# A decoder layer on one core: a prologue written out per engine, and a new order of the work of a step

## The chip, the cores and the metric

One Trainium2 chip, one of its cores. The time is the device time of one execution of the program, in microseconds. Engines: TensorE (PE, with its weight loads PEld), VectorE (DVE), ScalarE (ACT), GpSimd (POOL) and SyncE (SP), which issues most of the loads.

## The reference

A pre-norm decoder layer on x, 32 batches of 112 tokens of width 256, with a context of 375 rows per batch, all float32:

```python
x = x + self_attn(layernorm(x))              # 16 interleaved heads' projections, rotation, one causal softmax over D = 256
x = x + cross_attn(ctx, ctx, layernorm(x))   # softmax(q k^T / 16) v, with Wq, Wk, Wv, Wo and biases
x = x + moe(layernorm(x))                    # router over 8 experts, top 1; y = (x W_e^T + b_e) * prob
```

## The kernel before, in words

Two batches form a pair (G = 2), and there are NP = 16 pairs. The work is a software pipeline over steps s = -3 to 17, written once per engine as `step(s, k, half)`. Steps 2 to 11 are a hardware loop of two steps a turn, the others are unrolled; `live(p)` leaves out what does not exist for a pair (L260). In step s an engine works on

- pair s + 3: statistics of the first norm (`first_norm`, DVE L781), its small powers on GpSimd (`powers(.., 0, ..)`, L1080 on),
- pair s + 2: `first_transposes` (PE L337), products of queries and keys (L345), rotation (DVE L799, GpSimd L1099), values (`first_v`, L354),
- pair s + 1: first attention: `first_scores` (L367), the masked minimum (`first_min`, L806), the exponential p (ACT L706), its transposes (L376), `first_y` (L383), `first_residual` (DVE L820, tile x1), the norm of it (h2, ACT L626), `cross_transposes` (L390),
- pair s: cross attention, with Wq and Wk folded into `wqk` and Wv and Wo into `wvo`: `cross_queries` (L399) in two groups c, evacuated by ACT L686 to `qt`; `cross_scores` (L411) for g = 0, 1; minimum (`cross_min`, DVE L834), exponential xp (ACT L720), transposes (L423), `cross_z` (L429), `cross_out` (L440),
- pair s - 1: second residual (`cross_residual`, L843), norm, router logits (`router_bias`, L857), `route` (L870),
- pair s - 2: `routing` (exponential of `dif`, ACT L692), `ranks` (PE L447), row numbers (`route_rows`, L887, `route_row` with tile `pos`, L899), and the scatter of rows to a scratch in memory, sorted by expert (GpSimd L1121).

Every engine runs its own list in order, so the order in `step` is the order of the work. The eight PSUM banks are shared: bank 0 holds both kinds of transposes (`ps_T`) and the second group of cross queries, bank 5 the first group, a half of the values and of z, banks 6 and 7 the cross scores, the transposed probabilities and the outputs.

Before step 0 the weights are folded: `router_mean`, `router_values`, `fold_weights(0)` and `router_out` in step -2, `fold_weights(1)` and `fold_biases` in step -1 (PE L589 to L601). TensorE first runs 20 matmuls on a constant (L538).

After pair 13's scatter, VectorE makes the first table of tiles (`early_turns`, step 15). A tile is 128 rows of one expert: SyncE loads its rows, ACT norms (eh) and evacuates the transposes (ehT, L670), TensorE multiplies by the expert's weights, VectorE adds bias and residual (ey, eo), GpSimd scatters the rows to the output (L1136). There are 5 turns of 7 tiles; the first turn is interleaved with steps 16 and 17, and the last tables (`other_turns`) come behind step 17 on VectorE.

## Time and profile before

| what | value |
|---|---|
| median of 3 runs | 335.97 us (332.06 to 336.87) |
| the profiled execution | 336.32 us, its span 334.5 us |
| TensorE busy | 302.1 us (90%), weight loads 256.0 (77%) |
| VectorE, ScalarE, GpSimd busy | 214.4 (64%), 182.4 (55%), 199.5 (60%) |
| queries of step 0, of step 1 | at 32.04 us, at 46.77 us |
| first expert tile's norm | at 269.97 us |

Busy times are averages over stages with different limits: the prologue to 32 us, the steps to some 269 us, the tiles to the end. Times inside the profile are counted from the start of the span.

### The profile page before, as it was taken

The numbers are of one execution on the slowest core, as the hardware profiler recorded it, in microseconds if no ns is written. First come the engines' busy times: TensorE is split into PE (matmuls) and PEld (weight loads), VectorE is DVE, ScalarE is ACT, GpSimd is POOL, SyncE is SP. The second block draws the span as 40 slices with busy tenths as digits, with TensorE's granted clock in tenths as the row PEclk, the third lists the DMA queues.
The fourth block names the chain that finished last, engine by engine and source line by source line (L and its number), as shares of the span: only waits on it lengthen the run. The fifth ranks groups of instructions, "written<-read, shape, count | busy, mean of one in ns | idle before, by whom it ended". The sixth has DMA issues, their size and how long they took to land.

```text
span 334.5 us, 7387 instructions
## 1 busy us (share of the span) xinstructions
PE 302.1 (90%) x1850; PEld 256.0 (77%) x1851; DVE 214.4 (64%) x802; ACT 182.4 (55%) x577; POOL 199.5 (60%) x383
## 2 busy tenths in 40 slices
PE   8877999999999999999999999999998778698960
PEld 8866898797979788897979798887967556576750
DVE  1433557685777677685767677685663658667770
ACT  2345566656565565656565665656554356376630
POOL 2409083676667585766667585766743437667772
PEclk9979999999999999999999999999999989699995
DMA  7906394534425152534435251524330145467620
GB/s 220 383 20 257 110 401 179 188 80 168 149 116 208 61 187 55 186 77 164 134 127 195 70 198 55 186 78 167 109 126 9 31 115 167 134 187 209 200 89 16
DMA packets 16149, 48.61 MB, mean 145 GB/s; under 512 B 2567, under 2 KB 10759, under 8 KB 13824
## 3 DMA queue, kind: packets, MB, share of 16 engines
q1 hardware_dynamic: 12480, 39.15, 34.8%
q0 software_dynamic: 3504, 8.96, 8.0%
q10 hardware_dynamic: 144, 0.26, 0.2%
q8 instruction: 8, 0.13, 0.2%
q14 instruction: 13, 0.11, 0.1%
HBM read 39.40 MB, written 9.38 MB: 146 GB/s over the span
## 4 chain that ended last, share of the span: by engine, by line
PE 51%; DVE 18%; issue 11%; POOL 7%; ACT 6%; DMA 3%; POOLq 1%; DVEq 1%; ACTq 1%; SPq 0%
PE bank L419 11%; PE bank L521 8%; PE bank L436 6%; PE bank L351 4%; PE bank L387 4%; DVE st L770 4%; PE bank L342 3%; POOL rs L1089 3%; PE bank L444 3%; PE bank L363 3%; ACT qt L686 3%; DVE x L826 2%; PE bank L512 2%; DVE ey L983 2%; ACT h L626 2%
## 5 line engine op out<-in xcount | busy, mean ns | idle before, releaser
L1086 POOL TENSOR_SCALAR ve<-mv 112x2 f32<-112x2 f32 x48 | 10.8, 225 | 73.3 <-DVE mv L778 72.6
L1121 POOL DMA_INDIRECT routed_rows<-rowx,pos x32 | 32.2, 1007 | 24.4 <-DVE pos L903 16.4
L436 PEld LDWEIGHTS bank<-xpT,cx 128*128 128x128 f32 x384 | 45.2, 192 | 0.6 <-DVE x L826 0.3
L419 PE MATMUL bank<-cx,qt 128*112 128x375 f32 x128 | 45.6, 479 | 0.0
L436 PE MATMUL bank<-xpT,cx 128*128 128x112 f32 x384 | 45.4, 275 | 0.2
L1136 POOL DMA_INDIRECT out<-eo,eid x35 | 34.4, 984 | 13.9 <-issue 7.3
L521 PE MATMUL bank<-wexp,ehT 128*128 x140 | 40.1, 414 | 0.8 <-ACT ehT L670 0.7
L444 PE MATMUL bank<-wvo,zT 128*112 128x264 f32 x128 | 31.2, 387 | 0.4 <-ACT zT L633 0.4
L351 PE MATMUL bank<-h1T,wself 128*128 128x224 f32 x128 | 30.3, 363 | 0.4 <-ACT h1T L633 0.4
L849 DVE SCALAR_TENSOR_TENSOR rowx<-bank,rix,x1b 112x264 f32<-112x264 f32 x32 | 14.3, 488 | 24.1 <-PE bank L444 18.5
L837 DVE TENSOR_REDUCE mnx<-bank 112x1 f32<-112x375 f32 x32 | 17.4, 547 | 19.0 <-PE bank L419 16.2
L521 PEld LDWEIGHTS bank<-wexp,ehT 128*128 128x128 f32 x140 | 26.3, 209 | 4.2 <-issue 1.7
L626 ACT ACTIVATE h<-xs,nm,rs 112x256 f32<-112x256 f32 x32 | 17.6, 599 | 21.6 <-POOL nm L1091 21.6
L407 PE MATMUL bank<-h2T,wqk 128*128 128x224 f32 x128 | 26.9, 353 | 1.3 <-ACT h2T L633 1.3
L419 PEld LDWEIGHTS bank<-cx,qt 128*112 128x112 f32 x128 | 20.5, 179 | 9.2 <-ACT qt L686 0.2
L720 ACT ACTIVATE xp<-bank,mnx 112x375 f32<-112x375 f32 x32 | 18.3, 573 | 15.9 <-DVE mnx L837 15.7
L407 PEld LDWEIGHTS bank<-h2T,wqk 128*128 128x128 f32 x128 | 24.1, 190 | 2.7 <-issue 1.5
L633 ACT ACTIVATE zT<-bank 128x224 f32<-128x224 f32 x32 | 11.1, 347 | 26.4 <-PE bank L436 26.4
L444 PEld LDWEIGHTS bank<-wvo,zT 128*112 128x112 f32 x128 | 21.3, 177 | 5.0 <-ACT zT L633 0.6
L661 ACT ACTIVATE eh<-er_rows 128x256 f32<-128x256 f32 x35 | 20.7, 596 | 8.0 <-DMA er_rows<-routed_rows 7.1
L1089 POOL TENSOR_TENSOR rs<-ve,mhalf 112x2 f32<-112x2 f32 x32 | 22.8, 714 | 2.7
L1107 POOL TENSOR_TENSOR x1b<-x,bvo 112x264 f32<-112x264 f32 x32 | 23.2, 745 | 1.0 <-issue 0.9
(146 smaller groups left out, 705.0 us busy)
## 6 DMA issues: line engine op xcount, KB each, us to landing
cx<-in_ctxs SPq DMA_DIRECT2D x16, 1518.0 KB, 6.3
er_rows<-routed_rows SPq DMA_DIRECT2D x35, 130.0 KB, 2.4
xs<-in_x SPq DMA_DIRECT2D x16, 224.0 KB, 2.7
wexp<-in_w_expert SPq DMA_DIRECT2D x1, 2048.0 KB, 8.8
routed_rows<-padt POOLq DMA_DIRECT2D x2, 520.0 KB, 4.8
bexp<-in_b_expert SPq DMA_DIRECT2D x1, 1024.0 KB, 10.8
wfold<-in_w_fold SPq DMA_DIRECT2D x1, 768.0 KB, 8.5
cst<-in_consts SPq DMA_DIRECT2D x1, 724.0 KB, 5.9
```

The costliest lines, as they stand in the source:

```text
L351: m = pe.matmul(ps[:, c], wself[:, n, c], h1T[:, c].rearrange("p g t -> p (g t)"), start=True, stop=True)
L407: m = pe.matmul(ps_qt[c].rearrange("p g t -> p (g t)"), wqk[:, n, c * P:(c + 1) * P], h2T[:, n].rearrange("p g t -> p (g t)"), start=(n == ...
L419: m = pe.matmul(ps_xs[g], qt[:, c, g], cx[:, slot, g, NAT + c * S:NAT + (c + 1) * S], start=(c == 0), stop=(c == HALF - 1))
L436: m = pe.matmul(ps_z[c][:, g], cx[:, slot, g, n * D + c * P:n * D + (c + 1) * P], xpT[:, g, n], start=(n == 0), stop=(n == ST - 1))
L444: m = pe.matmul(ps_o[g], zT[:, c, g], wvo[:, c], start=(c == 0), stop=(c == HALF - 1))
L521: m = pe.matmul(ps_tile[k][:, D:2 * D], ehT[:, k, c], wexp[:, bass.ds(starts[k] + c * D, D)], start=(c == 0), stop=(c == HALF - 1))
L626: a = act.activation(dst[:, g], src(g), ACT.Identity, bias=nm[n, slot][:, g:g + 1], scale=rs[n, slot][:, g:g + 1])
L661: act.activation(eh[:, k], er_rows[:, k, 0:D], ACT.Identity, bias=er_rows[:, k, C_SHIFT:C_SHIFT + 1], scale=er_rows[:, k, C_RSTD:C_RSTD + ...
L1089: pool.tensor_tensor(rs[n, slot][:, :], ve[n][:, :], mhalf[0:T, :], ALU.pow).then_inc(g_pow[n], 1)
L1107: a = pool.tensor_tensor(x1b[:, slot, g], x1[:, slot, g], bvo[:, :], ALU.add)
L1121: pool.indirect_dma_start(out=scratch, out_offset=bass.IndirectOffsetOnAxis(ap=pos[:, slot, g:g + 1].bitcast(U32), axis=0), in_=row[:, slo ...
L1136: pool.indirect_dma_start(out=out_rows, out_offset=bass.IndirectOffsetOnAxis(ap=eid[:, k:k + 1], axis=0), in_=eo[:, k], in_offset=None, bo ...
```

## The change

- The steps start at s = 0. What steps -3 to -1 did is written out on each engine, ahead of the steps, in an order of its own: statistics, norm and transposes of pair 1 come before the folds; the last fold, the biases and the values of pair 1 come after the value product of pair 0.
- The loads: `wval` and `wfold` are issued by ScalarE behind `wself`; the cosine and sine tables hold one copy per token and are broadcast when read; the tables of tile numbers go to one row `tabs` with a load of its own; the bias table shrinks to 6 columns, with `bout` (one row, broadcast over tokens) beside it.
- TensorE's step: `cross_scores` for both g stand behind the first scores, `first_transposes` behind the transposes of the first probabilities, and one group of cross transposes ahead of `first_y`. The cross queries and scores take c = 1 first.
- ScalarE's step: queries evacuated first, then the norm of pair s + 2; the first exponential, one cross exponential, the two evacuations, the other cross exponential; `routing` moves from pair s - 2 at the head to pair s - 1 at the end of the step.
- VectorE's step: row numbers whole ahead of the cross minima, `norm_means(s - 1, 2)` behind them, `router_bias` behind the rotations.
- GpSimd's step: `powers(s + 2, 0)` at the head in place of `powers(s + 3, 0)` at the end, the scatter ahead of the router's powers, `with_bias` behind the powers of pair s + 1.

```diff
-            for s in range(-3, 2):
+            for s in range(0, 2):
                 step(s, s % 2, s // 2)
...
             def cross_queries(p):
-                if live(p + 1):
-                    wait(pe, a_v, p + 2)
-                for c in range(HALF):
+                for c in (1, 0):
+                    if c == 0 and live(p + 1):
+                        wait(pe, a_v, p + 2)
...
+                if live(s):
+                    cross_scores(s, k, half, 0)
+                    cross_scores(s, k, half, 1)
+                if live(s + 1):
+                    first_probs_T(s + 1)
                 if live(s + 2):
                     first_transposes(s + 2)
                 if live(s):
-                    cross_scores(s, k, half, 0)
-                if live(s + 1):
-                    first_probs_T(s + 1)
-                if live(s):
-                    cross_scores(s, k, half, 1)
+                    cross_probs_T(s, 0)
                 if live(s + 1):
                     first_y(s + 1)
...
+            router_mean()
+            pe.wait_ge(l_ident, 16)
+            first_transposes(0)
+            router_values()
+            pe.wait_ge(a_self, 1)
+            first_product(0, 0)
+            first_product(0, 1)
+            pe.wait_ge(a_vr, 1)
+            first_v(0)
+            first_transposes(1)
+            pe.wait_ge(l_fold, 16)
+            fold_weights(0)
+            first_scores(0)
+            first_product(1, 0)
+            first_product(1, 1)
+            router_out()
+            first_probs_T(0)
+            first_y(0)
+            pe.wait_ge(a_fold, 1)
+            pe.wait_ge(a_wor, 1)
+            fold_weights(1)
+            fold_biases()
+            first_v(1)
+            cross_transposes(0)
             steps(pe, step)
...
 @@ ScalarE's step
-                    for n in range(3):
+                    for n in range(4):
                         tile(0, n)
...
+                if live(s - 1):
+                    routing(s - 1)
                 if isinstance(s, int) and s == NP:
                     tile(0, 4)
                     tile(0, 5)
...
 @@ VectorE's prologue and step
+            first_norm(0, 0, 16)
+            norm_means(0, 0)
+            centred_router()
+            dve.wait_ge(d_mv[0], 1)
+            first_norm(1, 1, 16)
+            norm_means(1, 0)
+            own_constants()
...
-                if live(s - 1):
-                    router_bias(s - 1, 1 - k)
-                if live(s - 2) and not (isinstance(s, int) and s == NP):
                     route_row(s - 2, k)
                 if live(s):
                     cross_min(s, 0)
-                    cross_min(s, 1)
...
 @@ GpSimd's step
+                if live(s + 2):
+                    powers(s + 2, 0, k)
+                if isinstance(s, int) and s == NP:
+                    powers(s - 1, 2, 1 - k)
+                if live(s - 2):
+                    scatter(s - 2, k, 16 + (half - 1) * 16 * G)
+                if live(s - 1) and not (isinstance(s, int) and s == NP):
+                    powers(s - 1, 2, 1 - k)
+                if live(s + 1):
+                    powers(s + 1, 1, 1 - k)
```

TensorE in a step of the middle (step 12), from the first scores (`qr`, `kr`) to the second half of the products of pair s + 2 (`wself`). Before:

```order
L373 MATMUL bank<-kr,qr 112x112 x4
L342 MATMUL bank<-cst,h 128x112 x4
L419 MATMUL bank<-cx,qt 112x375 x2
L380 MATMUL bank<-cst,p 112x112 x2
L419 MATMUL bank<-cx,qt 112x375 x2
L387 MATMUL bank<-v,p1T 112x264 x2
L426 MATMUL bank<-cst,xp 128x112 x3
L351 MATMUL bank<-h1T,wself 128x224 x2
```

Now:

```order
L378 MATMUL bank<-kr,qr 112x112 x4
L424 MATMUL bank<-cx,qt 112x375 x4
L385 MATMUL bank<-cst,p 112x112 x2
L347 MATMUL bank<-cst,h 128x112 x4
L431 MATMUL bank<-cst,xp 128x112 x3
L392 MATMUL bank<-v,p1T 112x264 x2
L356 MATMUL bank<-h1T,wself 128x224 x2
```

The four transposes of h moved from ahead of all cross scores to behind them, and the first transposes of xp from behind the value product (`v`, `p1T`) to ahead of it.

VectorE in the same step, from the row numbers (`rk`, `pos`) on; `mnx` is the cross minimum, `lg` the router's logits, `ri` and `rix` the reciprocals of the two softmax sums. Before:

```order
L897 TENSOR_TENSOR rk<-rk,oh 112x16
L860 SCALAR_TENSOR_TENSOR lg<-rowx,wrt 112x8 x2
L903 TENSOR_REDUCE pos<-rk 112x2
L837 TENSOR_REDUCE mnx<-bank 112x1 x2
```

Now:

```order
L925 TENSOR_TENSOR rk<-rk,oh 112x16
L931 TENSOR_REDUCE pos<-rk 112x2
L865 TENSOR_REDUCE mnx<-bank 112x1
L846 RECIPROCAL ri<-sum 112x2
L865 TENSOR_REDUCE mnx<-bank 112x1
L804 BN_AGGR mv<-st 112x2 x2
L854 SCALAR_TENSOR_TENSOR x<-bank,ri,xs 112x264 x2
```

The logits left this place (they stand behind the four rotations now), the first reciprocal came between the minima, and the router's means (`mv`) behind them.

ScalarE in steps 16 and 17, at the tiles; `er` is the exponential of `routing`, `eh` and `ehT` a tile's norm and evacuation. Before:

```order
L661 ACTIVATE eh<-er_rows 128x256
L670 ACTIVATE ehT<-bank 128x256
L661 ACTIVATE eh<-er_rows 128x256
L670 ACTIVATE ehT<-bank 128x256
L661 ACTIVATE eh<-er_rows 128x256
L670 ACTIVATE ehT<-bank 128x256
L661 ACTIVATE eh<-er_rows 128x256
L670 ACTIVATE ehT<-bank 128x256
L692 ACTIVATE er,sr<-dif 112x8 x2
```

Now:

```order
L673 ACTIVATE eh<-er_rows 128x256
L682 ACTIVATE ehT<-bank 128x256
L673 ACTIVATE eh<-er_rows 128x256
L682 ACTIVATE ehT<-bank 128x256
L718 ACTIVATE er,sr<-dif 112x8 x2
L673 ACTIVATE eh<-er_rows 128x256
L682 ACTIVATE ehT<-bank 128x256
L673 ACTIVATE eh<-er_rows 128x256
L682 ACTIVATE ehT<-bank 128x256
```

`er` of pair 15 stood behind six tiles and now stands behind four, ahead of the evacuations of tiles 4 and 5.

## Rows read from the trace of the kernel before

**Rows 1.** Timeline of TensorE, one step; columns: start, us, engine, line, operation, idle before.
```profile
108.26 1.02 PE L373 MATMUL bank<-kr,qr 128*112 128x112 f32 x8
109.47 0.70 PE L342 MATMUL bank<-cst,h 112*128 112x112 f32 x4 [0.19 <-ACT qt L686]
110.01 1.43 PE L419 MATMUL bank<-cx,qt 128*112 128x375 f32 x4
...
112.74 1.05 PE L387 MATMUL bank<-v,p1T 112*112 112x264 f32 x4
...
119.39 0.55 PE L396 MATMUL bank<-cst,h 112*128 112x112 f32 x4
...
121.56 1.68 PE L407 MATMUL bank<-h2T,wqk 128*128 128x224 f32 x8
```

**Rows 2.** Timeline of the other engines in the same step.
```profile
111.05 0.16 DVE L903 TENSOR_REDUCE pos<-rk 112x2 int32<-112x16 f32 x1
111.48 0.55 DVE L837 TENSOR_REDUCE mnx<-bank 112x1 f32<-112x375 f32 x1 [0.26 <-PE bank L419]
...
113.52 0.95 POOL L1121 DMA_INDIRECT routed_rows<-rowx,pos  x1 [0.30 <-issue]
113.88 0.89 DVE L826 SCALAR_TENSOR_TENSOR x<-bank,ri,xs 112x264 f32<-112x264 f32 x2 [0.33 <-DVE ri L818]
...
117.84 1.09 ACT L626 ACTIVATE h<-x,nm,rs 112x256 f32<-112x256 f32 x2 [0.21 <-POOL nm L1091]
```

**Rows 3.** Timeline of TensorE and ScalarE in steps 14 and 15.
```profile
244.09 1.02 PE L373 MATMUL bank<-kr,qr 128*112 128x112 f32 x8
244.95 1.43 PE L419 MATMUL bank<-cx,qt 128*112 128x375 f32 x4
...
261.94 0.57 ACT L720 ACTIVATE xp<-bank,mnx 112x375 f32<-112x375 f32 x1 [2.55 <-DVE mnx L837]
...
262.66 1.06 PE L426 MATMUL bank<-cst,xp 112*128 112x112 f32 x6 [1.30 <-ACT xp L720]
```

**Rows 4.** Windows: stretch, length, each engine's busy time, granted clock, DMA share, GB/s.
```profile
20.00:22.00 2.00, 1.70 (x4) 1.34 (x5) 0.00 (x0) 0.16 (x1) 0.00 (x0) 0.53 0.03 8
22.00:24.00 2.00, 2.00 (x8) 1.79 (x8) 1.47 (x4) 0.00 (x0) 0.00 (x0) 0.62 0.00 0
...
106.51:121.56 15.05, 14.86 (x98) 12.82 (x97) 10.89 (x41) 9.19 (x31) 10.07 (x21) 1.00 0.39 132
```

**Rows 5.** The prologue: two rows of the timeline, then the chain that ended last.
```profile
13.81 0.74 DVE L770 BATCH_NORM_STATS2 st<-xs 112x6 f32<-112x256 f32 x2
...
18.60 0.73 PE L342 MATMUL bank<-cst,h 112*128 112x112 f32 x4 [1.39 <-ACT h L626]
...
14.57 0.79 PE bank L488 x8
...
20.30 2.07 PE bank L387 x4
...
24.52 1.78 PE bank L464 x8
...
28.07 0.32 PE bank L502 x4
...
29.15 1.22 PE bank L363 x8
...
32.04 1.75 PE bank L407 x8
```

**Rows 6.** Timeline of VectorE and ScalarE at the turn to the tiles.
```profile
265.93 0.22 DVE L942 TENSOR_SCALAR tab_row<-off,w 1x16 int32<-1x16 f32 x1
...
281.28 0.17 DVE L891 TENSOR_TENSOR rk<-bank,base 112x16 f32<-112x16 f32 x1
...
277.24 0.38 ACT L670 ACTIVATE ehT<-bank 128x256 f32<-128x256 f32 x1 [0.34 <-PE bank L512]
...
279.86 0.21 ACT L692 ACTIVATE er<-dif 112x8 f32<-112x8 f32 x1 [1.16 <-DVE dif L874]
```

More of the change, by code:

```diff
@@ L722, in step @@
[L722 to L728 removed]
+                if live(s + 1):
+                    first_probs(s + 1)
+                if live(s):
+                    cross_probs(s, 0)
+                if live(s + 1):
+                    evacuate(p1T[:, :, :], ps_pT, pe_pT, s + 2, pe_y, s + 1, a_pT)
@@ L1040, in step @@
                     rotate(s + 2, 1)
+                if isinstance(s, int) and s == NP:
+                    dve.wait_ge(d_tab, EARLY_TURNS)
+                    dve.wait_ge(l_bexp, 16)
+                    starts.extend(table(tab_b, 0, mybir.EngineType.DVE, (E - 1) * D))
+                    for n in range(4):
+                        tile(0, n, 16, starts)
                 if live(s - 1):
+                    router_bias(s - 1, 1 - k)
                     router_max(s - 1)
```

323 lines of the change are left out of this document (163 added, 160 removed).

## The prediction

> **What bounds the kernel now.** I read the page first: TensorE is busy for 90% of the span at nearly full granted clock, the other engines for 55 to 64%. Then the timeline of one step in the middle. The same step repeats for every pair of batches: from the queries at 106.51 to the next at 121.56 are 15.05 us [rows 1, 4]. In this step TensorE has only one printed idle place, 0.19 us ahead of the first transposes, put down to ScalarE's evacuation of the queries [rows 1]. The reader is to see there that the real hole is larger than printed: from the start of the first scores to the start of what follows are 109.47 - 108.26 = 1.21 us, while in step 14, where the cross scores follow directly and nothing waits, the same scores take 244.95 - 244.09 = 0.86 us [rows 1, 3]. So 0.35 us of a step is waiting. Everything else in the step lies back to back: the time of the middle is the sum of TensorE's work, and a shift of any other engine's work is worth nothing there unless TensorE waits for it. Then the two ends: the prologue, where TensorE reaches the queries of step 0 only at 32.04 us [rows 5], and the turn to the expert tiles, where four engines hand work to one another.
>
> **Term 1, the prologue: -3.6 us.** It removes no arithmetic, only order; the loads it shrinks (constants from 724 to about 300 KB, bias table from 357 KB to 3 KB plus a broadcast row) come sooner or as before, and the weight folds already started when they landed or later, so I give the loads no gain of their own. The new order puts the second pair's statistics ahead of all but the router's centring. In the old order those statistics start at 13.81 and the second transposes at 18.60, 4.8 us later, of which 0.2 was ScalarE being busy [rows 5]. In the new one the centring waits for two small matmuls behind the warm-up, so the statistics start at about 9.6 and the transposes at 9.6 + 4.6 = 14.2. From there TensorE's list is nearly solid: transposes 0.4, first fold 1.8 (the same size as the second, [rows 5]), first scores 0.86 [rows 3], the two products of pair 1 about 1.5, router_out 0.8 [rows 5]: 19.6. Two small transposes 0.2 and a wait for their evacuation of about 0.6: 20.4. The value product 1.05 less overlap, 0.9 [rows 1]: 21.3. Second fold 1.8: 23.1. The biases, from the end of the second fold at 26.30 to 28.39, 2.1: 25.2 [rows 5]. From the values of pair 1 to the queries the old trace needs 32.04 - 29.15 = 2.9 [rows 5]: 28.1; the norm of pair 0 now lands on ScalarE in that stretch, and I add 0.3. Queries at 28.4 in place of 32.04: 3.6 us. Both ends: if TensorE also waits 1 to 2 us for a load or an order of queues I have not seen, 2; if nothing waits, 4.8.
>
> What sits in that stretch now: the value product of pair 0 took 2.07 us [rows 5] against 1.05 in the middle [rows 1], and the granted clock was 0.53 and 0.62 from 20 to 24 us [rows 4], so TensorE was on its lower level of 1.2 GHz for most of it, after two stretches with holes. I count the new order at 2.4 GHz, because its longest hole up to that point is 1 us. If the clock falls again, the products cost about 2 us more, which is in the lower end above.
>
> The Trainium skill ("TensorE: Matmul & The Clock Gate", section "What's actually happening") says that the default state is throttled and that activity releases it; by that a prologue with its holes closed stays fast, and the sum is the one above. Taken the other way, with the holes merely moved to 25 to 28 us ahead of step 0, its rule would put the first microseconds of step 0 on the lower level and give 2 us back; the trace of before agrees in that its fall comes after holes, and shows no case of the other kind.
>
> **Term 2, the middle: -0.2 us in each of 13 steps, -2.6 us.** The first transposes wrote the bank of the second query group and so waited for its evacuation. Now the cross scores come there, the group in that bank is computed and evacuated first, and the second evacuation has 0.23 + 0.86 + 0.6 us of other work above it. The 0.35 us go. What is late next: (a) the transposes of the first cross probabilities. Count from the start of the first scores. The cross scores start at 0.86, VectorE can take the minimum 1.47 later (110.01 to 111.48, [rows 1, 2]), at 2.33; but the row numbers now stand whole ahead of it. `pos` started at 2.79 [rows 2] behind the router bias of 0.3, so now at 2.5, and the minimum at 2.7. It takes 0.55 [rows 2], the exponential starts at about 3.3, and in step 15 the transposes followed 0.72 us behind its start (261.94 to 262.66, [rows 3]): 4.05. TensorE is there at 0.86 + 2 x 1.3 + 0.2 + 0.54 = 4.2. No wait. (b) The probabilities' evacuation now queues behind that exponential on ScalarE; the value product could start at about 4.5, and TensorE would start it at 4.4: 0.1. (c) The second transposes wait for the norm of x: in the old step the norm h starts at 117.84, needs 1.09, and TensorE wants it at 119.39 [rows 1, 2], 0.4 us of slack, of which x being some 0.1 later and TensorE 0.3 earlier leave nothing. So 0.35 less 0.15: 0.2. Ends: 0.35 if (b) and (c) fall out well, -0.1 (a loss) if the four small waits add. On GpSimd the scatter now stands ahead of the two small norms and the bias addition behind them; its list is about 12 of 14.8 us, and VectorE's router bias moves behind the rotations, in front of 1.6 us of routing that ends about when the next residual is ready. Both are covered by the 15 us of TensorE, with a few tenths to spare (GpSimd and VectorE are busy for 10.1 and 10.9 us of the old step, issue times left out, [rows 4]).
>
> Steps 0 and 14 are chains through all engines, not TensorE's sum: I give them 0 together (step 14 has its value product 0.2 later and no hole to close).
>
> **Term 3, the turn to the tiles: -0.65 + 2.3 us.** In step 15 the row numbers and the cross minima no longer stand behind the router bias, which waited for GpSimd. So the scatter of pair 13 goes out some 1.5 us earlier, and the early table, whose row starts come at 265.93 [rows 6] and then become the last thing the row loads wait for, some 0.4; as the old start was set by the scatter, the first tile starts 0.65 earlier. Against it: ScalarE's `routing(15)` moves from step 17 to the end of step 16, ahead of its tiles 4 and 5. It waits for `dif`, which VectorE makes only after tile 3. The old trace has the evacuation of tile 4 at 277.24 and `er` at 279.86 [rows 6], so tile 4 is now evacuated at 279.86 + 0.4 + 0.6 = 280.9, 3.6 us later. TensorE runs tiles 4 and 5 behind that (2 x 1.1) and then the ranks of pair 15: about 283.4. VectorE's `rk`, at 281.28 before [rows 6], comes at about 283.6, 2.3 us later, and behind it stand the last tables, tiles 5 and 6, and on GpSimd the last scatter with 31 row scatters behind it, one behind the other to the end. So the end moves by the full 2.3. Ends: 0.5, if the holes that GpSimd has later absorb it; 4, if TensorE's clock falls once more.
>
> **Sum.** -3.6 - 2.6 - 0.65 + 2.3 = -4.55 us against the profiled execution's own 336.32 us: 331.8 us. That execution is 0.35 above the median of the three (335.97), within their spread, so I leave it. A measurement of this kernel tells about 2% from no change, 6.7 us: 329.25 to 342.7.
>
> **The rivals.**
> B, the middle gives its whole hole and the turn costs little: 13 x 0.35 = 4.55, the prologue 4.3, the turn +0.3: 336.32 - 8.6 = 327.8. For it: the waits (b) and (c) are tenths, at the edge of what the rows resolve; the three engines have 25 to 45% free. Against: `er` must wait for `dif` by the program's text. Chance 0.27.
> C, the prologue's gain is lost to the clock or a load, the rest as forecast: 336.32 - 1.2 - 2.6 + 1.65 = 334.2. For it: the rows at 0.53 and 0.62. Against: the holes in the new list are shorter. Chance 0.11.
> D, the hole is only moved (the change does not do what it says in the middle): TensorE waits for the probabilities instead, 0 per step: 336.32 - 3.6 + 1.65 = 334.4. For it: (b) and (c) both on ScalarE, in order. Against: 4.2 against 4.05 in (a). Chance 0.12.
> E, slower: GpSimd's list becomes the loop. From `pos` at 111.05 the second scatter ends at 114.47, 3.4 us [rows 2]; a small norm takes about 1.6 of the 3.96 us from x to h [rows 2], and there are two of them; then h 1.1, and 7.5 from the second transposes at 119.39 through queries and scores to the next `pos` at some 126.1: with 0.4 between the engines some 15.6 us if they all stood in one line, and 14 if the router's norm is done before x is ready. If the router's norm stands whole in front of the norm of x, TensorE waits 1.1 us more in each step, and 13 of them give 336.32 - 4.55 + 14.3 = 346. The whole turns slower than before once the wait is more than 0.35 us a step above my count. Against: by my count GpSimd is free 0.5 us before the statistics of x come. Chance 0.08.
> The forecast keeps 0.42; its own spread is 329.5 to 334.
>
> **How the numbers follow.** The likeliest is 331.8. Low end: 326, which takes in B and most of its spread. High end: 336.5, which takes in C and D; E is left out, with half of what lies below 326: some 0.15 together. Faster by over 2% means below 329.25: most of B and a tail of the forecast, 0.31. Slower by over 2%: E alone, 0.07. The rest, 0.62.
>
> **What would show it.** In the timeline after: queries of step 0 at 28.4 (27.2 to 30); queries to queries 14.85 in the middle, with no wait on the evacuation of the queries and small ones ahead of the value product or the second transposes; ScalarE idle ahead of `er` while tile 4 stands behind it, and VectorE's `rk` of pair 15 some 3 us or more behind the end of tile 3. Wrong it would be if a step takes 15.05 or more, if the granted clock falls between 14 and 30 us, or if the last part, from the first tile to the end, is not longer than before.

## The result and the profile after

The changed kernel takes 341.4 us (median of 4 runs, 340.42 to 342.92), the kernel before in the same job 335.38 us: a ratio of 1.0198, 95% interval [1.011, 1.0285]. It is slower, by about 2%. The forecast was 331.8 us with a range of 326 to 336.5: the time lies outside. Some executions of every kernel here take over 1.5% longer than its fastest; the ratios leave them out, the medians do not.

The profiled execution took 340.42 us, its span is 338.6 us against 334.5. From the starts of the cross queries of each step in TensorE's timeline (the row that closes [rows 1]) the 4.1 us split up as follows; a step runs from its queries to the next. (The medians differ by 6.0 us: the execution profiled of the kernel before, 336.32 us, is above its median, that of the changed kernel below. So one execution each says more of the steps, which repeat, than of the two ends.)

| stretch | before | after | difference | forecast |
|---|---|---|---|---|
| to the queries of step 0 | 32.04 | 27.77 | -4.27 | -3.6 |
| steps 0 and 1 | 29.07 | 28.70 | -0.37 | 0 and one step's -0.2 |
| steps 2 to 13 | 12 x 15.10 | 12 x 15.73 | +7.47 | 12 x -0.2 |
| queries of step 14 to the end | 92.16 | 93.43 | +1.27 | +1.65 |

The two ends came out about as forecast. Nearly the whole miss lies in the middle, where a step should have got 0.2 us shorter and got 0.62 us longer. There the steps last 16.00 and 15.53 us in turn.

The busy times of the page say on which engine to look: VectorE went from 214.4 to 241.8 us with the same number of instructions, the others stayed.

```profile
PE 301.7 (89%) x1850; PEld 255.0 (75%) x1851; DVE 241.8 (71%) x802; ACT 182.6 (54%) x577; POOL 199.3 (59%) x383
```

The lines of the page's chain have VectorE at 22% and name `lg`, the router logits, among the costliest steps:

```profile
PE 56%; DVE 22%; issue 10%; DMA 4%; ACT 3%; POOL 2%; DVEq 1%; SPq 1%; POOLq 1%; ACTq 0%
PE bank L424 12%; PE bank L527 7%; PE bank L441 6%; PE bank L449 5%; PE bank L412 5%; DVE lg L888 4%; PE bank L356 4%; DVE st L796 3%; PE bank L392 3%; PE bank L378 3%; PE bank L368 2%; PE bank L347 2%; DMA xs<-in_x 2%; DVE x L854 2%; PE bank L431 2%
```

One line of the groups by tile gives the size (minimum, median and maximum of one instruction in ns), here of the changed kernel:

```profile
L888 DVE SCALAR_TENSOR_TENSOR lg<-rowx,wrt x32: 194/500/2029, 53.2 to 281.8; 112x8 f32<-112x8 f32 x32
```

and the same line of the kernel before:

```profile
L860 DVE SCALAR_TENSOR_TENSOR lg<-rowx,wrt x32: 217/222/229, 50.7 to 279.2; 112x8 f32<-112x8 f32 x32
```

An instruction on eight numbers a row takes up to 2.03 us. What runs beside it is in the timeline of VectorE in step 5 and of GpSimd at the same time (start, duration in us):

```profile
112.11 0.89 DVE L854 SCALAR_TENSOR_TENSOR x<-bank,ri,xs 112x264 f32<-112x264 f32 x2 [1.55 <-issue]
...
115.71 0.61 DVE L831 TENSOR_TENSOR tk<-bank,cst 128x448 f32<-128x448 f32 x1
116.24 2.44 DVE L888 SCALAR_TENSOR_TENSOR lg<-rowx,wrt 112x8 f32<-112x8 f32 x2
118.71 0.17 DVE L896 TENSOR_REDUCE mxr<-lg 112x2 f32<-112x16 f32 x1
118.92 0.39 DVE L902 TENSOR_TENSOR dif<-lg,mxr 112x16 f32<-112x16 f32 x1
119.34 0.58 DVE L906 SCALAR_TENSOR_TENSOR key<-dif,cst 112x16 f32<-112x16 f32 x1
...
121.97 0.89 DVE L877 SCALAR_TENSOR_TENSOR rowx<-bank,rix,x1b 112x264 f32<-112x264 f32 x2 [0.49 <-issue]
...
115.97 1.45 POOL L1157 TENSOR_TENSOR x1b<-x,bvo 112x264 f32<-112x264 f32 x2
117.38 1.27 POOL L1149 TENSOR_TENSOR qr<-tq 128x224 f32<-128x224 f32 x2
118.62 1.27 POOL L1149 TENSOR_TENSOR kr<-tk 128x224 f32<-128x224 f32 x2
```

The reader is to see three things. The pair of logits begins 0.27 us behind the start of GpSimd's `x1b` and ends at 118.68, within 0.03 us of the end of `qr` (117.38 + 1.27 = 118.65): it was kept waiting beside the additions. Next, `dif` and `key` are long as well. Last, `rowx`, the second residual, which heads VectorE's step, starts at 121.97, and TensorE's cross scores wait for it:

```profile
107.04 2.77 PE L424 MATMUL bank<-cx,qt 128*112 128x375 f32 x8 [0.33 <-issue]
...
110.90 1.11 PE L392 MATMUL bank<-v,p1T 112*112 112x264 f32 x4
...
119.48 1.68 PE L412 MATMUL bank<-h2T,wqk 128*128 128x224 f32 x8
...
123.19 1.51 PE L424 MATMUL bank<-cx,qt 128*112 128x375 f32 x4 [0.94 <-DVE rowx L877]
```

So the loop of the changed kernel is: cross scores to the end of the value product and the first residual, 112.11 - 107.04 = 5.07; VectorE's list from there to `rowx`, 121.97 - 112.11 = 9.86; `rowx` to the cross scores, 123.19 - 121.97 = 1.22; together 16.15 us. The scores write the banks that the second residual reads, so in both orders TensorE can't start them before `rowx` is done. In the old order the first transposes stood ahead of the scores, which began at 110.01 [rows 1], 3.13 us behind the start of `rowx`, and VectorE itself was idle for 1.13 us ahead of it:

```profile
106.88 0.89 DVE L849 SCALAR_TENSOR_TENSOR rowx<-bank,rix,x1b 112x264 f32<-112x264 f32 x2 [1.13 <-issue]
```

Both reserves, 1.9 us behind `rowx` and 1.1 ahead of it, are used up in the changed kernel.

### The profile page after: what moved, and what is told of

It is laid out like the page before. It is cut to its first block, busy times and chain, and to the rows that moved or that the text cites. A ratio compares the mean times of both kernels' runs of the same rounds, so it can differ in the third digit from the quotient of the medians.

```text
span 338.6 us, 7376 instructions
## 1 busy us (share of the span) xinstructions
PE 301.7 (89%) x1850; PEld 255.0 (75%) x1851; DVE 241.8 (71%) x802; ACT 182.6 (54%) x577; POOL 199.3 (59%) x383
## 4 chain that ended last, share of the span: by engine, by line
PE 56%; DVE 22%; issue 10%; DMA 4%; ACT 3%; POOL 2%; DVEq 1%; SPq 1%; POOLq 1%; ACTq 0%
PE bank L424 12%; PE bank L527 7%; PE bank L441 6%; PE bank L449 5%; PE bank L412 5%; DVE lg L888 4%; PE bank L356 4%; DVE st L796 3%; PE bank L392 3%; PE bank L378 3%; PE bank L368 2%; PE bank L347 2%; DMA xs<-in_x 2%; DVE x L854 2%; PE bank L431 2%
## 5 line engine op out<-in xcount | busy, mean ns | idle before, releaser
L424 PE MATMUL bank<-cx,qt 128*112 128x375 f32 x128 | 44.0, 486 | 6.6 <-DVE rowx L877 4.5
L527 PE MATMUL bank<-wexp,ehT 128*128 x140 | 39.1, 406 | 4.0 <-ACT ehT L682 4.0
L424 PEld LDWEIGHTS bank<-cx,qt 128*112 128x112 f32 x128 | 21.3, 176 | 22.0 <-issue 8.6
L888 DVE SCALAR_TENSOR_TENSOR lg<-rowx,wrt 112x8 f32<-112x8 f32 x32 | 32.8, 1065 | 0.0
L527 PEld LDWEIGHTS bank<-wexp,ehT 128*128 128x128 f32 x140 | 25.6, 203 | 7.4 <-issue 5.0
L854 DVE SCALAR_TENSOR_TENSOR x<-bank,ri,xs 112x264 f32<-112x264 f32 x32 | 14.3, 488 | 22.5 <-issue 19.9
L356 PE MATMUL bank<-h1T,wself 128*128 128x224 f32 x128 | 29.4, 355 | 0.4 <-ACT h1T L645 0.4
L449 PEld LDWEIGHTS bank<-wvo,zT 128*112 128x112 f32 x128 | 21.3, 177 | 5.0 <-ACT zT L645 0.6
L356 PEld LDWEIGHTS bank<-h1T,wself 128*128 128x128 f32 x128 | 23.0, 190 | 1.5 <-issue 0.4
L733 ACT ACTIVATE qt<-bank,bqk 128x224 f32<-128x224 f32 x32 | 14.3, 448 | 17.0 <-PE bank L412 17.0
```

Source lines behind the costliest of these rows:

```text
L356: m = pe.matmul(ps[:, c], wself[:, n, c], h1T[:, c].rearrange("p g t -> p (g t)"), start=True, stop=True)
L424: m = pe.matmul(ps_xs[g], qt[:, c, g], cx[:, slot, g, NAT + c * S:NAT + (c + 1) * S], start=(c == 1), stop=(c == 0))
L449: m = pe.matmul(ps_o[g], zT[:, c, g], wvo[:, c], start=(c == 0), stop=(c == HALF - 1))
L527: m = pe.matmul(ps_tile[k][:, D:2 * D], ehT[:, k, c], wexp[:, bass.ds(starts[k] + c * D, D)], start=(c == 0), stop=(c == HALF - 1))
L854: a = dve.scalar_tensor_tensor(out=x1[:, slot, g], in0=ps_y[g], scalar=ri1[:, g:g + 1], in1=xs[:, slot, g], op0=ALU.mult, op1=ALU.add)
L888: a = dve.scalar_tensor_tensor(out=lg[:, g], in0=rowx[:, slot, g, 0:E], scalar=row[:, slot, g, C_RSTD:C_RSTD + 1], in1=wrt[0:T, (2 * HALF ...
```

## The experiments

Theory: VectorE's instructions with two SBUF inputs are kept out while GpSimd adds, and with the cross scores now close behind the second residual VectorE's lateness reaches TensorE. Rival: the step is longer for the new order itself (the rivals D and E of the prediction). The steps below are means over steps 2 to 13 of the profiled execution; "rest" is the span less the start of the queries of step 0. That start differs from run to run by more than a us among kernels with the same prologue, so the rest is the steadier number; it is that of one execution all the same. The ratios are to the kernel before in the same job (335.38 us for the rows down to "prologue alone", 335.59 for the four from "logits and routing" to "GpSimd with one input", 336.12 for the last four), so medians of different jobs are compared through them.

| run | median us (runs) | ratio to before, 95% | first queries | step | rest |
|---|---|---|---|---|---|
| before | 335.38 | 1 | 32.04 | 15.10 | 302.5 |
| after | 341.4 (4) | 1.0198 [1.011, 1.0285] | 27.77 | 15.73 | 310.8 |
| logits before rotations | 335.91 (10) | 1.0029 [0.9987, 1.0071] | 27.61 | 15.29 | 306.7 |
| old kernel, logits behind | 346.77 (4) | 1.0365 [1.0277, 1.0452] | 31.68 | 16.14 | 312.8 |
| routing back | 338.24 (10) | 1.0102 [1.0068, 1.0137] | 28.03 | 15.73 | 307.8 |
| prologue alone | 334.37 (10) | 1.0004 [0.9956, 1.0052] | 28.14 | 15.21 | 303.7 |
| logits and routing | 334.73 (10) | 1.0016 [0.9978, 1.0054] | 28.79 | 15.30 | 303.4 |
| all routing early | 327.49 (4) | 0.9791 [0.9709, 0.9874] | 29.31 | 14.66 | 296.0 |
| VectorE unrolled | 340.65 (4) | 1.0154 [1.0046, 1.0263] | 31.43 | 15.53 | 310.0 |
| GpSimd with one input | 331.62 (10) | 0.9915 [0.9873, 0.9956] | 28.77 | 14.78 | 299.8 |
| spare pair, one input | 331.21 (4) | 0.9862 [0.9785, 0.9939] | 30.94 | 14.99 | 300.8 |
| spare pair, two inputs | 331.29 (4) | 0.99 [0.9815, 0.9984] | 28.62 | 15.06 | 299.5 |
| early, routing(15) kept | 329.61 (4) | 0.9843 [0.9759, 0.9927] | 28.34 | 14.66 | 298.9 |
| early and unrolled | 326.58 (4) | 0.9733 [0.9643, 0.9823] | 31.03 | 14.62 | 294.9 |

### Logits before the rotations

```diff
                     norm_means(s + 1, 1)
+                if live(s - 1) and not (isinstance(s, int) and s == NP):
+                    router_bias(s - 1, 1 - k)
                 if live(s + 2):
                     rotate(s + 2, 0)
                     rotate(s + 2, 1)
...
-                    router_bias(s - 1, 1 - k)
+                    if isinstance(s, int) and s == NP:
+                        router_bias(s - 1, 1 - k)
                     router_max(s - 1)
                     route(s - 1)
```

> The new kernel, with one move: VectorE's router_bias (tile lg) of steps 1 to 15 stands ahead of the four rotations, where GpSimd is between its small norms, and not behind them, where GpSimd runs its additions x1b, qr and kr. Theory A (in the new place the two small instructions, each with two SBUF tensor inputs, are held up by GpSimd's additions, 2.4 us a step in place of 0.4, and this makes VectorE's list the bound): lg falls from a mean of 1065 ns to 200 to 300 ns, TensorE's wait for rowx goes, the step goes from 15.75 to 14.6 to 15.1 us, the whole 7 to 11 us faster than the new kernel, 330 to 335 us. Rival B (the new order is too long in itself, through the value product, x and GpSimd's list, and lg only fills time that VectorE would wait anyway): lg gets short too, but the step stays at 15.5 us or more and the time within 3 us of the new kernel's 341.4.

5.5 us of the loss went, less than the 7 to 11 expected, and `lg` was back at 221 ns. But the next two-input instruction took its place: `dif`, which in the changed kernel took 346 ns in the mean, took 1529 here, while `mxr`, a reduction of one input that lay under `x1b` as well, took 0.16 us. So it isn't the logits, it is the place, and the kind of instruction.

```profile
114.81 0.16 DVE L896 TENSOR_REDUCE mxr<-lg 112x2 f32<-112x16 f32 x1
115.00 1.80 DVE L902 TENSOR_TENSOR dif<-lg,mxr 112x16 f32<-112x16 f32 x1
...
114.07 1.45 POOL L1160 TENSOR_TENSOR x1b<-x,bvo 112x264 f32<-112x264 f32 x2
115.48 1.28 POOL L1152 TENSOR_TENSOR qr<-tq 128x224 f32<-128x224 f32 x2
```

The steps are 15.55 and 15.09 us in turn: half a microsecond of some other origin is left in every other step.

### The old kernel with its logits behind the rotations

The old kernel, `router_bias` of steps 1 to 15 moved to the head of the `router_max`, `route` list.

```diff
-                if live(s - 1):
+                if isinstance(s, int) and s == NP:
                     router_bias(s - 1, 1 - k)
...
                 if live(s - 1):
+                    if not (isinstance(s, int) and s == NP):
+                        router_bias(s - 1, 1 - k)
                     router_max(s - 1)
                     route(s - 1)
```

> The old kernel, with one move: router_bias of steps 1 to 15 behind the rotations, ahead of router_max, as in the new one. Theory A: there GpSimd runs qr and kr, so lg grows from 223 ns to 800 ns or more each. VectorE of the old kernel has about 1.1 us idle ahead of the second residual, so some of it is hidden: the step 15.1 to 15.8 us, the whole 1 to 8 us slower than the old one. Rival B (the length of lg comes from something else of the new kernel): lg stays near 220 ns and the time within 1 us of the old one's.

This one move makes the kernel before slower by 11.4 us, more than the 8 at most that I expected, while `lg` itself grew by less: from 223 to 501 ns, to 1.05 us for a pair. A step grew by 1.04 us, as much as the pair takes at its new place. My reading: the pair left a place where VectorE was waiting and went into a line in which each waits for the other, here VectorE's statistics of the next x, GpSimd's powers, ScalarE's norm, then its evacuation of the queries, then TensorE's first transposes with the cross scores behind them. The size also says what the rest of the change did: here the pair stands beside `qr` alone, and the 2.44 us of the changed kernel need `x1b` too, which the new order of GpSimd moved to this place.

```profile
111.32 1.09 ACT L626 ACTIVATE h<-xs,nm,rs 112x256 f32<-112x256 f32 x2 [2.54 <-POOL nm L1093]
...
112.32 0.76 ACT L686 ACTIVATE qt<-bank,bqk 128x224 f32<-128x224 f32 x2
...
113.22 0.70 PE L342 MATMUL bank<-cst,h 112*128 112x112 f32 x4 [1.26 <-ACT qt L686]
```

### Routing of pair 15 back in step 17

```diff
                 if isinstance(s, int) and s == NP + 1:
+                    routing(NP - 1)
                     tile(0, 6)
...
-                if live(s - 1):
+                if live(s - 1) and not (isinstance(s, int) and s == NP):
                     routing(s - 1)
```

> The new kernel, with routing(15) on ScalarE back in step 17, ahead of tile 6, where the old one has it. My theory of the turn to the tiles: rk of pair 15 comes 2 to 3 us earlier against the first tile's norm (from 13.9 us behind it to 11.3), and the last part ends 1.2 to 2.3 us earlier: 339 to 340.2 us in place of 341.4. Rival: GpSimd's row scatters are the bound of the last part and have holes enough, so the whole moves by less than 0.7 us.

The steps are those of the changed kernel to 0.01 us; from the queries of step 14 to the end are 90.33 us in place of 93.43: 3.1 us come back (3.2 in the median), for the 1.2 to 2.3 expected. `rk` of pair 15 moved further than I had counted: from 13.87 us behind the first tile's norm (286.30 - 272.43) to 9.76 (282.56 - 272.80), not to 11.3.

### The prologue alone

The new loads and the new prologue, with the step of the kernel before on every engine.

> The new prologue, loads and tables with the old order of a step on all engines (GpSimd's powers of pair 2 are added to the prologue, since the old step makes those of pair s + 3). Theory A, with the gains of the two parts additive: queries of step 0 at 27.6 to 28.2 us in place of 32.04, the step at 15.05 us, the whole 3.5 to 4.8 us faster than the old kernel: 330.6 to 332 us. Rival: the 4.3 us are given back in the first steps (a load or the routing lands late, the clock falls), and the whole is within 2 us of the old one.

The queries of step 0 stand at 28.14, 3.9 us earlier than before, and the span is 2.7 us shorter, but the ratio is 1.0004 [0.9956, 1.0052]: between 1.5 us faster and 1.7 slower. So my expectation of 3.5 to 4.8 us failed and the rival, within 2 us, came true. In the profiled pair 1.8 us of the earlier start are lost again by step 13, most of them in step 0 (15.02 us for 14.57) and in two steps of 15.7 us (3 and 13) among steps of 15.1. The 2.7 us by which the span is shorter are partly the choice of executions: that of before, 336.32 us, lies 1.65 above the median of the 21 that the ratio is taken to (334.67, 331.81 to 336.67), that of this kernel, 333.70, lies 0.5 below its own. The earlier start itself is not such a choice: the old prologue was profiled twice, with the queries at 32.04 and, in the kernel with its logits behind, at 31.68. Where the rest of it goes, the runs do not show; what the new prologue is worth in the time stays open between the two bounds.

### Logits and routing together

The edits of the first and third run.

> The changed kernel with the logits ahead of the rotations and the exponentials of routing(15) back in step 17: the edits of two earlier runs together. Theory (their gains lie in different places, the loop and the turn to the tiles, and add up): 341.4 - 5.5 - 3.2 = 332.7 us, a ratio near 0.992. Rival (both only move VectorE's lateness, so the later of the two stalls swallows the other's gain): 335 to 336, as with the logits alone. In the trace the steps stay at 15.54 and 15.09 in turn, dif stays at 1.5 us.

The rest of the span is 3.3 us shorter than with the logits alone, about as much as the routing gave by itself (3.1). So in the profiled executions the gains add up. In the medians it does not show: 334.73 us is 2 us above the sum of 332.7 and nearer to the rival's 335 to 336, and the ratio is only 0.0013 below that of the logits alone, with intervals that overlap.

### The whole routing list early

```diff
                     norm_means(s + 1, 1)
+                if live(s - 1) and not (isinstance(s, int) and s == NP):
+                    router_bias(s - 1, 1 - k)
+                    router_max(s - 1)
+                    route(s - 1)
                 if live(s + 2):
                     rotate(s + 2, 0)
                     rotate(s + 2, 1)
```

with the old place behind the rotations kept for step 16 alone, and the routing of pair 15 back in step 17.

> The changed kernel with VectorE's whole list of the routing (logits, mxr, dif, key, idx, oh) ahead of the rotations, beside GpSimd's powers instead of its additions, and the exponentials of routing(15) back in step 17. Theory (what costs is a VectorE instruction with two SBUF inputs while GpSimd adds; with none there, lg, dif, key and oh all fall to 0.15 to 0.4 us, VectorE ends each step about 1.5 us earlier, the first result of the next step no longer keeps TensorE's cross scores waiting, and GpSimd's additions don't get later since x1b stands ahead of them): every step 15.05 to 15.1, so 332.7 - 6 x 0.45 = 330 us, ratio 0.984. Rival (the wait at the head of every other step has nothing to do with VectorE being late, but is the loop's own turn): steps stay 15.54 and 15.09 in turn, 332.7. A second rival: the rotations come 1.5 us later, qr and kr with them, and TensorE's first scores wait for kr: steps of 16 us and more, 345.

327.49 us, below even the 330 expected, with steps of 14.66 for the 15.05 that the theory gave. The list is now 1.4 us long in all, and lies beside GpSimd's powers, of which `rs` also reads two SBUF tensors, but of two numbers a row: `oh` under it keeps its 0.17 us. The rotations behind it, which read PSUM and one table in SBUF, keep their 0.61 us under `x1b`:

```profile
111.34 0.34 DVE L889 SCALAR_TENSOR_TENSOR lg<-rowx,wrt 112x8 f32<-112x8 f32 x2
111.72 0.17 DVE L897 TENSOR_REDUCE mxr<-lg 112x2 f32<-112x16 f32 x1
111.92 0.17 DVE L903 TENSOR_TENSOR dif<-lg,mxr 112x16 f32<-112x16 f32 x1
112.13 0.17 DVE L907 SCALAR_TENSOR_TENSOR key<-dif,cst 112x16 f32<-112x16 f32 x1
...
112.54 0.17 DVE L913 TENSOR_TENSOR oh<-cst,idx 112x16 bf16<-112x16 f32 x1
...
114.23 0.61 DVE L832 TENSOR_TENSOR tk<-bank,cst 128x448 f32<-128x448 f32 x1
114.76 0.74 DVE L797 BATCH_NORM_STATS2 st<-xs 112x6 f32<-112x256 f32 x2
...
117.06 0.89 DVE L878 SCALAR_TENSOR_TENSOR rowx<-bank,rix,x1b 112x264 f32<-112x264 f32 x2 [1.13 <-PE bank L449]
...
112.26 0.71 POOL L1144 TENSOR_TENSOR rs<-ve,mhalf 112x2 f32<-112x2 f32 x1
...
113.19 1.45 POOL L1162 TENSOR_TENSOR x1b<-x,bvo 112x264 f32<-112x264 f32 x2
```

VectorE waits for TensorE again (1.13 us ahead of `rowx`), and in the middle TensorE has no printed wait at all. Its window of one step is the cleanest of the case (length, busy time of PE, PEld, DVE, ACT, POOL, granted clock, DMA):

```profile
102.07:116.68 14.61, 14.61 (x98) 12.82 (x97) 10.23 (x41) 9.34 (x31) 10.11 (x22) 1.00 0.41 136
```

Against the 15.05 of [rows 4] that is 0.44 us less: the new order of TensorE's work is worth more than twice the 0.2 us of the forecast, once VectorE is out of the way.

### VectorE's loop written out

The changed kernel; only the loop over pairs of steps on VectorE is unrolled.

```diff
-            steps(dve, step)
+            for s in range(0, NP + 2):
+                step(s, s % 2, s // 2)
```

> The changed kernel, VectorE's loop over pairs of steps written out (the other engines keep theirs); its instructions and their order stay the same. In the changed kernel rowx at the head of every even step starts 0.5 to 0.6 us after VectorE is free, in odd steps at once, and steps last 16.0 and 15.53 us in turn. Theory (that half microsecond is the turn of VectorE's loop, seen since the second residual now stands at its head with TensorE waiting): all steps 15.53, 6 x 0.47 = 2.8 us less, 338.6 us, ratio to before 1.010. Rival (rowx waits for the scatter of the step before last, or for another engine, in even steps alone): steps stay 16.0 and 15.53 in turn, 341.4.

The regular alternation went: the steps that were 16.00 are 15.56 or 15.57, the others 15.33 to 15.71, and the mean of steps 2 to 13 is 15.53, where the theory said 15.53 for all. So about half a microsecond at the head of an even step is the turn of VectorE's loop. The changed kernel shows it by itself as well: its loop ends with step 11, and step 12, the next even one, takes 15.41. Of the 2.8 us expected the steps give 2.3 and the median 0.75; the ratio's interval [1.0046, 1.0263] takes in both, and no change. The profiled execution took 343.25 us, the longest of the four, so of it only the steps are used. Whether the longer code costs anything elsewhere, it can't show.

### GpSimd with one input

The changed kernel with GpSimd's additions as multiplications by 1.0; the second product of the rotations and the folded bias are left out.

```diff
-    pool.tensor_tensor(x1b[:, slot, g], x1[:, slot, g], bvo[:, :], ALU.add)
+    pool.tensor_scalar(x1b[:, slot, g], x1[:, slot, g], 1.0, None, ALU.mult)
```

and likewise for `qr` and `kr`; ahead of each of the three stands one more increment of a semaphore that nobody waits for. The result is not the layer's.

> The changed kernel, with GpSimd's additions (x1b, qr, kr) replaced by multiplications of one input by 1.0: the second product of each rotation and the folded bias are left out. Order and waits are the same. Theory A (VectorE's two-input instruction and GpSimd's two-input instruction keep each other out): lg falls from 2.4 to 0.3 to 0.5 us for the pair, steps 15.1 to 15.5, 334 to 337 us. Rival B (any instruction of GpSimd that reads and writes SBUF all the time keeps VectorE's two-input ones out): lg stays at 1 us an instruction wherever it lies beside them, and the time falls only by what GpSimd's instructions get shorter; 338 to 341.

GpSimd got slower (`x1b` 1.73 us in place of 1.45) and the kernel 9.8 us faster, which is more than the theory gave (steps of 14.78 for 15.1 to 15.5, 331.62 us for 334 to 337). The logits stand at the same place, wholly under `x1b`, and take 0.47 us for the pair:

```profile
113.44 0.47 DVE L888 SCALAR_TENSOR_TENSOR lg<-rowx,wrt 112x8 f32<-112x8 f32 x2
...
114.14 0.37 DVE L902 TENSOR_TENSOR dif<-lg,mxr 112x16 f32<-112x16 f32 x1
...
113.19 1.73 POOL L1159 TENSOR_SCALAR x1b<-x 112x264 f32<-112x264 f32 x2
```

So rival B falls, and theory A holds for this work. GpSimd's one-input multiplications cost VectorE's two-input instructions 0 to 0.2 us (`lg` at most 334 ns, `dif` 368), its two-input additions up to 2.

### A spare pair behind the rotations, with two inputs and with one

The version with the routing early, plus at the old place a pair of instructions whose result nobody reads: the logits' own instruction, or one with a single SBUF tensor and a scalar per row.

```diff
                     rotate(s + 2, 1)
+                if live(s - 1) and not (isinstance(s, int) and s == NP):
+                    for g in range(G):
+                        dve.scalar_tensor_tensor(out=lg2[:, g], in0=rowx[:, 1 - k, g, 0:E], ...)
```

> The same version, the spare pair at the same place being word for word the logits' instruction (rowx times rstd plus bias, two SBUF tensors), its result read by nobody. Theory: 2.3 to 2.5 us for the pair, as lg took in the changed kernel, against 0.34 us for the real lg 2 us ahead of it. VectorE ends its step 2.4 us later; 1.1 of it are idle time ahead of rowx and about 1.2 more lie between the end of rowx and TensorE's cross scores, so only the steps behind a turn of VectorE's loop (0.5 us more) wait, some 0.4 to 0.6 us in each of 5: 329.5 to 331 us. Rival (the 2.4 us were something of the logits themselves, their place in the chain or their wait, and not two inputs beside GpSimd): 0.3 us for the pair, 327.5 to 328.

> The version with VectorE's whole routing list ahead of the rotations (327.5 us), with a spare pair of instructions behind the rotations, where the logits stand in the changed kernel: rowx times rstd into a tile that nobody reads, 112x8, one SBUF tensor and a scalar per row. Theory (only two SBUF inputs are kept out by GpSimd): about 0.15 to 0.25 us each beside x1b and qr, and no change of the time, 327.5 to 328.5. Rival (any VectorE instruction at that place, under or just behind GpSimd's additions, is kept out): about 1 us each, 328 to 330.

With two inputs the pair took 2.39 us in one step and 1.00 in the next, while the real `lg` 3.4 us ahead of it (113.02 and 116.46) took 0.36, and the rest of the span grew by 3.5 us. In the one step the pair is as long as expected, in the next less than half of it; the time, 331.29 us, is just above the 329.5 to 331. But with one input it was no better, 832 ns an instruction in the mean against 867, the rest longer by 4.8 us, and there my theory, in the form "only two SBUF inputs", fell:

```profile
L1076 DVE TENSOR_SCALAR lg<-rowx 112x8 f32<-112x8 f32 x30 | 23.7, 832 | 0.0
L890 DVE SCALAR_TENSOR_TENSOR lg<-rowx,wrt 112x8 f32<-112x8 f32 x32 | 5.6, 218 | 0.3
```

The rival as I had put it, any VectorE instruction at that place, doesn't hold either: reductions and statistics there keep their times (`mxr` 0.16 above, `st` 0.74 beside `qr` in the version with the list early). What is kept out are two-input instructions and this one-input multiplication. The Trainium skill ("SBUF — State Buffer", section "Who interferes with whom") draws the line so: it has VectorE and GpSimd share one pair of ports, which VectorE needs for two SBUF inputs or in its two-port modes; it lists `tensor_scalar` among what can enter these modes and says that a reduction never contends on trn2. The two-input instructions and the reductions seen here agree with it, and so does the multiplication if it ran in such a mode, which no row shows; of the statistics the section says nothing by name. By the same section a GpSimd instruction with one SBUF input should keep VectorE's two-input ones out as well; the run with one input on GpSimd shows 0.2 us of that at most, and there the measurement decides.

### Routing(15) kept late in the best version

The version with the list early, without moving `routing(15)`.

> The version with the whole routing list ahead of the rotations, but with the exponentials of routing(15) left at the end of step 16 as in the changed kernel. Theory (they keep ScalarE's evacuations of tiles 4 and 5 and with them the ranks of pair 15 some 3 us back, whatever the steps do, as they cost 3.2 and 3.3 us from the first queries to the end in two earlier pairs): 327.5 + 3.2 = 330.7 us. Rival (with VectorE earlier in every step, dif of pair 15 comes early enough): 327.5 to 328.5.

The rest of the span is 298.9 against 296.0: 2.9 us, close to the 3.1 and 3.3 of the other two pairs. In the profiled executions three kernels with three different middles give the same price; the ratios of the three pairs differ by 0.0096, 0.0013 and 0.0052 (3.2, 0.4 and 1.7 us), with intervals that overlap, so the medians are too coarse to confirm it.

### Early and unrolled

> The version with the whole routing list ahead of the rotations and routing(15) back, and VectorE's loop written out. In that version VectorE is idle for 1.1 us ahead of rowx, so by the theory the turn of its loop is hidden: the steps stay at 14.6 to 14.7, and the time within the spread of 327.5. Rival (the loop's turn costs there too): the 14.73 of every other step go to 14.61, 0.6 us less in all. If the earlier unrolled run lost something outside of the steps (its queries of step 0 came 3.7 us later than in the changed kernel, more code to load being one reason), it shows here too: queries of step 0 at 31 us or later, and 329 to 331 us.

All steps 14.61 or 14.62: the 0.12 us that every other step still had are gone, as the rival had it, so the turn of the loop was not wholly hidden. The rest of the span is 294.9 against 296.0. The queries of step 0 came at 31.03, which is not the mark of the written-out loop: in the one-input spare run, whose loop is kept, they came at 30.94. The time of 329 us or more expected with such late queries did not come: 326.58 us (325.29 to 328.77), ratio 0.9733 [0.9643, 0.9823]. The intervals of this version and of the one with the loop kept overlap; both beat both kernels.

## Why the prediction was wrong

**Term 1, the prologue: right in the timeline, not shown in the time.** Queries at 27.77 for 28.4. The trace of the changed kernel has the second transposes at 13.62 (forecast 14.2), the value product of pair 0 at 19.97 (20.4), the second fold at 20.93 (21.3) and the values of pair 1 at 24.80 (25.2), with the value product at 1.11 us in place of the 2.07 of [rows 5]: the clock didn't fall, it was granted at 1.00 from 14 to 28 us.

```profile
13.62 0.73 PE L347 MATMUL bank<-cst,h 112*128 112x112 f32 x4 [0.51 <-ACT h L638]
14.19 1.91 PE L469 MATMUL bank<-wfold 128*128 128x256 f32 x8
...
19.97 1.11 PE L392 MATMUL bank<-v,p1T 112*112 112x264 f32 x4 [0.54 <-ACT p1T L645]
20.93 1.95 PE L469 MATMUL bank<-wout,wfold 128*128 128x264 f32 x8
...
27.77 1.75 PE L412 MATMUL bank<-h2T,wqk 128*128 128x224 f32 x8 [0.91 <-ACT h2T L645]
```

In other kernels with the same prologue the queries came from 0.2 us earlier to 3.3 us later (3.7 in the long execution of the kernel with VectorE unrolled), with a wait of up to 2.0 us ahead of the second transposes and, in two of them, slower products behind it, as in the early and unrolled one, where the granted clock was 0.72 from 15 to 19 us:

```profile
15.22 0.73 PE L347 MATMUL bank<-cst,h 112*128 112x112 f32 x4 [1.99 <-ACT h L638]
15.79 2.69 PE L469 MATMUL bank<-wfold 128*128 128x256 f32 x8
```

That is the lower end that I had named, and it happens. And the prologue alone changed the time by a ratio of 1.0004 [0.9956, 1.0052]: of the 3.6 us that the sum takes off at most 1.5 are borne out. The fall of the clock that I had read in the old prologue is no accident of one execution: in the old kernel with its logits behind, the granted clock is 0.50 and 0.65 from 20 to 24 us, after 0.53 and 0.62 in [rows 4], and the queries come at 31.68. So the start is earlier as forecast, and the error is that I passed it on to the end in full.

**Term 2, the middle: wrong, in one sentence.** "VectorE's router bias moves behind the rotations, in front of 1.6 us of routing that ends about when the next residual is ready. Both are covered by the 15 us of TensorE, with a few tenths to spare." Two steps failed in it.

The first is a price. I took the pair of logits at the 0.3 us of its old place; at its new one it costs 2.44 us, because GpSimd's additions run beside it. The trace of before showed the sign, in rows that I had read and passed over: there `key` already took 0.59 us beside `qr`, an instruction that took 0.17 at 267.52, where GpSimd ran nothing.

```profile
103.44 0.59 DVE L878 SCALAR_TENSOR_TENSOR key<-dif,cst 112x16 f32<-112x16 f32 x1
...
102.72 1.28 POOL L1099 TENSOR_TENSOR qr<-tq 128x224 f32<-128x224 f32 x2
...
267.52 0.17 DVE L878 SCALAR_TENSOR_TENSOR key<-dif,cst 112x16 f32<-112x16 f32 x1
```

The second is the cover. I set VectorE's 10.9 busy us against the 15 us of a step. But what matters is the line residual, list, next second residual, cross scores, and the change itself moved the cross scores close behind that residual. With 5.07 and 1.22 us of it outside, VectorE's list may last 14.61 - 6.3 = 8.3 us before TensorE waits (8.8 with the first leg of the version with the list early, 109.30 - 104.67 = 4.63); it lasted 9.86. The same reading finds the loop's turn, 0.5 us ahead of `rowx` in even steps, which the kernel before hid in its wait.

What I did argue in term 2, the hole behind the first scores and the small waits (a) to (c), held: none of these waits is printed, and without VectorE's lateness a step is 14.61 to 14.66 us, a gain of 0.44 to 0.49. The 0.2 was too small, even the 0.35 of rival B; where the 0.1 us above the hole comes from, the runs do not show. So the middle is a gain of some 5.3 us (12 x 0.44) under a loss of 12.8 (12 x (15.73 - 14.66)).

**Term 3, the turn to the tiles: near in sum, both parts too small.** ScalarE's exponentials of pair 15 wait 3.33 us for `dif`, with the evacuation of tile 4 behind them, as [rows 6] had suggested, and TensorE waits 2.96:

```profile
282.45 0.21 ACT L718 ACTIVATE er<-dif 112x8 f32<-112x8 f32 x1 [3.33 <-DVE dif L902]
...
283.83 1.13 PE L527 MATMUL bank<-wexp,ehT 128*128 x4 [2.96 <-ACT ehT L682]
...
286.30 0.17 DVE L919 TENSOR_TENSOR rk<-bank,base 112x16 f32<-112x16 f32 x1 [0.26 <-PE bank L459]
```

Undone, it gives back 2.9 to 3.3 us (three pairs), for 2.3 forecast. The sum of the stretch is +1.27 for +1.65, so by difference the other edits gained some 1.8 there, for 0.65; the first tile's norm itself comes only 0.4 us earlier behind the queries of step 14 (27.26 for 27.63), and where the remainder lies was not followed.

**The rivals.** The time came out on the side of E, but not by E: GpSimd is busy for the same 10.1 us a step, and TensorE's printed waits in the middle that name an engine are five on VectorE's `rowx` and one on ScalarE, none on GpSimd. The line of E also has a slip: from 119.39 to 126.1 are 6.7 us, not 7.5, so it adds up to 14.8, below a step of before. I had looked for the slower case on GpSimd's list, and it came through what GpSimd does to VectorE.

## What to carry to other kernels

A VectorE instruction with two SBUF inputs has no fixed price where GpSimd works on whole tiles (112x264 and 128x224 here): before moving one, read what GpSimd runs at the new place, and look in the old trace for any small instruction that is longer there than elsewhere. The busy share of an engine says little about its slack; walk the line of waits through it once around the loop, with the new order, and see what ended it. And when a reordering disappoints, look for a good order under it: here moving a few lines turned a loss of 2% into a gain of 2%.

## What the runs showed of the hardware

- The wait of VectorE isn't bounded by one GpSimd instruction, but it ends with the end of one. `x1b`, `qr` and `kr` are two instructions each, of 0.75, 0.66 and 0.65 us. In step 5 of the changed kernel the first of the logits ends at 116.74, 0.02 us behind the first `x1b`; the second starts at 116.66, is passed over at the ends of the second `x1b` (117.41) and the first `qr` (118.04), and ends at 118.68, 0.03 behind the second `qr`; `dif` and `key` then end 0.03 behind the first and the second `kr` (119.27 and 119.89). So VectorE is let in between two GpSimd instructions at some places and not at others; what decides it, the runs do not show. GpSimd lost nothing: `x1b` takes 1.45 us a pair beside the logits and without them.
- The turn of VectorE's loop of two steps costs about 0.5 us (0.49 ahead of `rowx` at 121.97), and shows in full only when the loop's first instruction is on the path; where VectorE had 1.1 us to spare there, 0.12 were left of it.
- TensorE's granted clock was 1.00 over the whole middle in all these kernels, at steps from 14.61 to 16.20 us: none of the loss in the middle is clock.
